# A two-layer transformer kernel: PSUM banks and order of the attention stage, and modulation in four column groups

### What does this kernel compute?

```python
mod = (silu(c) @ wmod).reshape(4, 6, 1, 256)          # c: (4, 256), wmod: (256, 1536)
sa, ca, ga, sb, cb, gb = (mod[:, i] for i in range(6))
ga = (2 * (ga >= 0) - 1) * maximum(abs(ga), 0.25)      # gb alike
h = layernorm(x) * (1 + ca) + sa
x = x + ga * attention(h)                              # 16 heads of 16, causal softmax
h = layernorm(x) * (1 + cb) + sb
x = x + gb * ffn(h)
# attention: rope on q and k; logits = q @ k.T / 4 + causal mask
#            out = softmax(logits) @ v; out @ wo.T
```

### What was edited?

Attention: `pv` uses bank 3 alone; the ring has banks 4 to 7. In the list of jobs beside the units, the maxima begin one step earlier and run on evenly, and `mT` comes one step earlier. `op` of the batch before stands after unit 2 instead of unit 1. Modulation: the four columns of `silu(c)` are padded with zeros to 32, and a `mod` job writes its 512 columns as four blocks of 32 rows and 128 columns, one below the other. VectorE's copies, the transposes and the gates work on 128 rows by 128 columns, and the gates are stored to DRAM by four transfers a layer instead of one. GpSimd clears the padded columns at the start.

```diff
--- before.py
+++ after.py
@@ -64,6 +64,7 @@
 XA1 = 2 * R1
 NVAL = 6
 NMX = NH // 4 + NH // 2
+MW = 32
 EPS = 1e-5
 SCALE = HD ** -0.5
 LORA = 16.0 / 64.0
@@ -141,12 +142,12 @@
         if b + 1 < B:
 
             steps = [[("stq", 0, 0)], [("stq", 0, 1)],
-                     [("stk", 0, i) for i in range(nk)], [("stq", 1, 0)],
-                     [("stq", 1, 1), 0], [("stk", 1, i) for i in range(nk)],
-                     [1, 2], [3], [4, 5], [6], [7, 8], [9], [10, 11], [], ["mT"], []]
+                     [("stk", 0, i) for i in range(nk)], [("stq", 1, 0), 0],
+                     [("stq", 1, 1), 1], [("stk", 1, i) for i in range(nk)] + [2],
+                     [3], [4, 5], [6], [7, 8], [9], [10, 11], [], ["mT"], [], []]
             if (L, b) == (0, 0):
                 steps = [[], [], [("stq", 0, 0)], [("stq", 0, 1), ("stk", 0, 0)], [("stq", 1, 0), 0], [("stq", 1, 1), 1],
-                         [("stk", 1, 0), 2], [3], [4, 5], [6], [7, 8], [9], [10, 11], [], ["mT"], []]
+                         [("stk", 1, 0), 2], [3, 4], [5], [6, 7], [8], [9, 10], [11], ["mT"], [], []]
             for step in steps[2 * u + 1 - first]:
                 if step == "mT":
                     job("mT", L, b + 1)
@@ -201,9 +202,9 @@
                 beside(L, b, u, True)
             if g and u % 2 == 0:
                 b2, q2 = (g - 2) // units, (g - 2) % units // 2
-                job("pv", L, b2, q2, banks=[3 + q2 // 2])
+                job("pv", L, b2, q2, banks=[3])
             if b < B:
-                if u == 1 and b > 0:
+                if u == 2 and b > 0:
                     job("op", L, b - 1)
                 beside(L, b, u, False)
 
@@ -364,7 +365,7 @@
     for half in range(2):
         job("mt", 1, half, banks=[6 + half])
     for L in range(2):
-        ring([5, 6, 7])
+        ring([4, 5, 6, 7])
         attention(L)
         if L == 0:
 
@@ -480,7 +481,7 @@
         down_high = sb("down_wide_high", [P, IC1, WIDE], F32R)
         sb("gate_bcast_end", [P, 3 * P], F32)
         modT = sb("modT", [P, 2, 8, B], F32)
-        scT = sb("silu_cT", [P, 2, DC, B], F32)
+        scT = sb("silu_cT", [P, 2, DC, MW], F32)
         stats = sb("stats", [P, TB, 6], F32)
         mv = sb("mean_var", [P, 8, TB, 2], F32)
         ve = sb("var_eps", [P, 8, TB], F32)
@@ -642,14 +643,13 @@
         mparts = mwide[:, :, 0:TB * 3 * NH].rearrange("p b (j s h) -> p b j s h", j=TB, s=3)
         mT, at = carve(arena, at, (2, S), BF16)
         mT = mT[0:KROWS]
-        gate4, at = carve(arena, at, (2, 2, D))
-        gate4 = gate4[0:B]
+        gate4, at = carve(arena, at, (2, 2, P))
         small["wo1"], at = carve(arena, at, (DC, D))
         gate[0], at = carve(arena, at, (B, D))
         assert at <= AR, at
 
         wmod, at = carve(wreg, 0, (2, DC, 6 * D))
-        modr = [carve(wreg, at + w, (6 * D,))[0] for w in (0, 6 * D)]
+        modr = [carve(wreg, at + w, (3, P))[0] for w in (0, 3 * P)]
 
         kt_at = qk_at + NH * S
         hid0, _ = carve(arena, kt_at + 2 * 2 * D, (2, 2 * S))
@@ -709,6 +709,7 @@
         vpad_ready, mhalf_ready = sem("vpad_ready"), sem("mhalf_ready")
         v_half = sem("value_half")
         rows_zeroed = sem("rows_zeroed")
+        columns_zeroed = sem("columns_zeroed")
         roped = sem("roped")
         parts_ready = sem("parts_ready")
         stack_ready = sem("stack_ready")
@@ -880,10 +881,14 @@
 
             def save_gates(L):
                 sp.wait_ge(gates_ready, L + 1)
-                sp.dma_start(gates_dram[L].rearrange("g b d -> b g d"), gate4[:, L, :, :]).then_inc(gates_saved, 16)
+                for half in range(2):
+                    for c in range(DC):
+                        rows = MW * (2 * half + c)
+                        sp.dma_start(gates_dram[L, half, :, c * P:(c + 1) * P],
+                                     gate4[rows:rows + B, L, half, :]).then_inc(gates_saved, 16)
 
             def spread_gates(L):
-                sp.wait_ge(gates_saved, 16 * (L + 1))
+                sp.wait_ge(gates_saved, 64 * (L + 1))
                 for half in range(2):
                     sp.dma_start(gate[half][:, :, :], gates_dram[L, half].unsqueeze(0).broadcast_to((P, B, D)))\
                         .then_inc(gate_landed, 16)
@@ -958,15 +963,17 @@
                     pe.wait_ge(silu_ready, L + 1)
                     need(pe, f"wmod{L}_{i}")
                     for c in range(DC):
-                        last = mm(pb[0:B, :], scT[:, L, c, :], wmod[:, L, c, i * 512:(i + 1) * 512],
-                                  start=c == 0, stop=c == DC - 1)
+                        for j in range(4):
+                            last = mm(pb[MW * j:MW * (j + 1), 0:P], scT[:, L, c, :],
+                                      wmod[:, L, c, i * 512 + j * P:i * 512 + (j + 1) * P],
+                                      start=c == 0, stop=c == DC - 1, skip_group_check=True)
                 elif kind == "mt":
                     L, half = key
                     need(pe, "identf")
                     after(pe, "mod", (L, 2 * half))
-                    for q, col in enumerate(range(3 * D * half, 3 * D * half + 4 * P, P)):
-                        last = nc.tensor.transpose(pb[:, q * B:(q + 1) * B], modr[L][0:B, col:col + P],
-                                                   small["identf"][0:B, 0:B])
+                    for q in range(1 + half):
+                        last = nc.tensor.transpose(pb[:, q * P:(q + 1) * P], modr[L][:, half + q, :],
+                                                   small["identf"][:, :])
                 elif kind == "xT":
                     L, half, b = key
                     st = step_of(*key)
@@ -1222,8 +1229,9 @@
         @block.scalar
         def _(act):
             need(act, "cT")
+            act.wait_ge(columns_zeroed, 1)
             for L in range(2):
-                nc.scalar.activation(scT[:, L, :, :], small["cT"][:, L, :, :], ACT.Silu).then_inc(silu_ready, 1)
+                nc.scalar.activation(scT[:, L, :, 0:B], small["cT"][:, L, :, :], ACT.Silu).then_inc(silu_ready, 1)
             for kind, key, banks in jobs:
                 pb = pt[:, banks[0], :] if banks else None
 
@@ -1515,17 +1523,18 @@
                 elif kind == "mod":
                     L, i = key
                     after_pe(dve, kind, key)
-                    vec.tensor_copy(modr[L][0:B, i * 512:(i + 1) * 512], pb[0:B, :]).then_inc(done[kind], 1)
+                    vec.tensor_copy(modr[L][:, i, :], pb[:, 0:P]).then_inc(done[kind], 1)
                 elif kind == "mt":
                     L, half = key
                     after_pe(dve, kind, key)
                     m = modT[:, L, 4 * half:4 * half + 4, :]
-                    link(vec.tensor_copy(m, pb[:, 0:4 * B].rearrange("p (q b) -> p q b", q=4)))
+                    columns = pb[:, 2 * MW * half:2 * MW * half + 4 * MW].rearrange("p (q b) -> p q b", q=4)
+                    link(vec.tensor_copy(m, columns[:, :, 0:B]))
                     vec.tensor_scalar(m[:, 2:4, :], m[:, 2:4, :], 1.0, None, ALU.add).then_inc(done[kind], 1)
                     if half:
 
-                        g = modr[L][0:B, :].rearrange("p (g k d) -> p g k d", g=2, k=3)[:, :, 2, :]
-                        a, s = tmp[0:B, :, :], gate4[:, L, :, :]
+                        g = modr[L][:, 1:3, :]
+                        a, s = tmp[:, :, 0:P], gate4[:, L, :, :]
                         link(vec.scalar_tensor_tensor(a, g, -1.0, g, ALU.mult, ALU.max))
                         vec.tensor_scalar(s, g, 0.0, 2.0, ALU.is_ge, ALU.mult)
                         link(vec.tensor_scalar(a, a, 0.25, None, ALU.max))
@@ -1881,6 +1890,7 @@
                 pool.wait_ge(zeroed, nzero[0])
                 gp.memset(vpad[q][:, 1, :, :], 0.0).then_inc(vpad_ready, 1)
 
+            gp.memset(scT[:, :, :, :], 0.0).then_inc(columns_zeroed, 1)
             gp.memset(mwide[:, :, :], 0.0).then_inc(rows_zeroed, 1)
             gp.memset(one_half[:, :, :], 0.0).then_inc(zeroed, 1)
             nzero[0] += 1
```

### What does the profiler show before the change?

The page is one execution under the profiler, slowest core; times in us unless marked ns, Lnnn a source line. Parts: engine busy times, 40 slices in busy tenths (PEclk is TensorE's granted clock), DMA queues, the critical chain, the costliest instruction groups (busy, mean ns, idle before and its releaser), DMA issues.

```text
span 712.4 us, 13612 instructions
## 1 busy us (share of the span) xinstructions
PE 641.2 (90%) x5008; PEld 519.7 (73%) x5008; DVE 486.2 (68%) x948; ACT 350.5 (49%) x613; POOL 288.2 (40%) x356
## 2 busy tenths in 40 slices
PE   7978989889999989999879898998897999999992
PEld 4456757668888767787758576787786899999992
DVE  3786576577665668467576756674895788888881
ACT  2343625355554443743628374344663556565661
POOL 2341211015444256334414342010365677777752
PEclk9979999999999999999999899999998999999997
DMA  8517000000000000000520000039665777777743
GB/s 292 154 57 314 2 1 2 2 1 2 1 1 1 0 1 1 1 1 0 182 101 17 1 17 1 17 122 368 223 226 184 246 190 206 205 198 197 190 104 82
DMA packets 22819, 69.70 MB, mean 98 GB/s; under 512 B 3918, under 2 KB 9438, under 8 KB 22226
## 3 DMA queue, kind: packets, MB, share of 16 engines
q0 software_dynamic: 9952, 31.92, 16.4%
q1 hardware_dynamic: 12802, 36.90, 14.7%
HBM read 52.02 MB, written 17.84 MB: 98 GB/s over the span
## 4 chain that ended last, share of the span: by engine, by line
PE 35%; DVE 16%; DMA 5%; issue 4%; ACT 4%; POOL 1%; SPq 0%; POOLq 0%; DVEq 0%; ACTq 0%
PE psum L1203 10%; PE psum L1101 4%; DVE gate_up L1807 3%; PE psum L1176 3%; PE psum L1066 3%; DMA lora_rows_dram<-lora_rows_out 3%; PE psum L987 2%; PE psum L1118 2%; DVE hidden_split L1823 1%; DVE lora_b_split L1784 1%; PE psum L996 1%; DVE arena L1600 1%; ACT arena L1231 1%; PE psum L1075 1%; PE psum L1208 1%
## 5 line engine op out<-in xcount | busy, mean ns | idle before, releaser
L1101 PE MATMUL psum<-hT_split,wgu_split 128*128 128x512 f32 x408 | 104.4, 407 | 1.6 <-issue 1.3
L1101 PEld LDWEIGHTS psum<-hT_split,wgu_split 128*128 128x128 f32 x408 | 77.1, 194 | 18.2 <-issue 2.4
L1313 ACT ACTIVATE arena<-psum 128x768 f32<-128x768 f32 x64 | 51.8, 809 | 77.2 <-PE psum L1048 76.9
L1231 ACT ACTIVATE arena<-psum 96x1024 bf16<-96x1024 bf16 (+4 forms) x80 | 62.6, 810 | 41.5 <-PE psum L987 24.5
L1932 POOL TENSOR_TENSOR wgu_split<-expert_weights,wgu_split 128x512 fp32r<-128x512 f32 (+1 forms) x34 | 43.8, 1289 | 92.8 <-ACT wgu_split L1349 92.8
L1579 DVE TENSOR_REDUCE arena<-psum 128x2 f32<-128x512 f32 (+1 forms) x96 | 60.9, 680 | 22.4 <-PE psum L1015 22.2
L1203 PE MATMUL psum<-down_wide_high,hidden_split 128*128 128x320 f32 x322 | 74.9, 319 | 0.1
L1118 PE MATMUL psum<-wd_split,hidden_split 128*128 128x256 f32 (+1 forms) x408 | 59.6, 296 | 1.0 <-DVE hidden_split L1697 1.0
L1905 POOL COPY arena<-arena 128x512 bf16<-128x512 bf16 x16 | 9.9, 617 | 115.0 <-DVE arena L1573 115.0
L1066 PE MATMUL psum<-arena 128*32 128x256 f32 (+1 forms) x1024 | 53.4, 354 | 2.7 <-ACT arena L1313 2.7
L1045 PE MATMUL psum<-arena 96*128 96x256 bf16 (+1 forms) x256 | 55.5, 254 | 0.0
(11 more groups left out here) (217 smaller groups left out, 1520.7 us busy)
## 6 DMA issues: line engine op xcount, KB each, us to landing
expert_weights<-in_wgu SPq DMA_DIRECT2D x1, 4224.0 KB, 13.8
lora_rows_dram<-lora_rows_out SPq DMA_DIRECT2D x8, 512.0 KB, 5.4
lora_b<-in_wb SPq DMA_DIRECT2D x8, 448.0 KB, 4.8
gate_rows_dram<-base_rows_out SPq DMA_DIRECT2D x8, 448.0 KB, 4.9
up_rows_dram<-base_rows_out SPq DMA_DIRECT2D x7, 448.0 KB, 2.8
expert_weights<-in_wmod SPq DMA_DIRECT2D x6, 512.0 KB, 7.0
expert_weights<-in_wd SPq DMA_DIRECT2D x1, 2176.0 KB, 18.5
expert_weights<-in_wbase SPq DMA_DIRECT2D x1, 1792.0 KB, 9.3
```

What stands on the lines that cost most here:

```text
L1101: last = mm(pb, wgs[:, n % 2, w, c, int(kind == "u"), :], hTs[:, d, c, :], start=t == 0, stop=t == len(terms) - 1)
L1231: nc.scalar.activation(dst, src, ACT.Copy).then_inc(done[kind], 1)
L1313: nc.scalar.activation(pr[n % 4], src, ACT.Exp, scale=SCALE).then_inc(done[kind], 1)
```

### How long did it take before?

| | before |
|---|---|
| median of 3 runs | 713.53 us |
| profiled execution, its own time | 714.25 us |
| its span | 712.4 us |
| granted TensorE clock, mean | 0.959 of full |
| TensorE busy | 641.2 us (90%) |
| VectorE busy | 486.2 us (68%) |
| ScalarE busy | 350.5 us (49%) |
| GpSimd busy | 288.2 us (40%) |

### What happened to the run time?

New time over old: 1.0074, so slower.

The changed kernel takes 716.38 us (median of 12 runs, 712.54 to 720.3), the kernel before beside it 710.92 us (median of 12, 708.35 to 717.62). The ratio is 1.0074, 95% interval 1.0046 to 1.0102: slower by 0.7%, where 702.5 us (695 to 710) and a gain of over 1% were forecast.

A forecast was written before the change was run, and what follows sets the result against it. TensorE, in order and not full, was taken as the engine everything waits for. 713.5 - 10.8 (half the attention waits) - 2 (modulation) + 1.3 (first batch) = 702; predicted 702.5 us, 695 to 710.

The forecast's parts named there:

- The list of waits as the cap, half of 21.6 us to come back.: Attention: TensorE's named waits, 21.6 us at most, are what the change can remove; half is counted as gain, 10.8 us.
- The transposition of the maxima comes half a unit earlier with its copy, so it should be ready.: Attention: first scores of a batch should no longer wait for the copy of the transposed maxima, 5.7 us at most.
- The output product: 2.8 us of waiting for the division to save.: Attention, both layers: the output product's waits for the division, 2.8 us of the 21.6 us that could go.
- Modulation: 2 us, at half the time per product.: Six modulation products of 1.8 to 1.9 us each: half the time in four column groups, 2 us off the kernel.
- The first product: Modulation product at the head of the kernel's chain: at half its time it gives about 1 us.
- The two said to give nothing: The first layer's next two modulation products, where the stacks wait for rope and GpSimd anyway: no gain.
- The three among the maxima: Three modulation products among the maxima: about 1 us together, since the reductions set the pace there.
- A loss of 1.3 us in the first batch, where the transposition follows the last maximum closely.: Very first batch: transposed maxima follow the last maximum after only a value product, a loss of perhaps 1.3 us.
- The rival named, "the waits are VectorE's own backlog and only move", 716 us.: Attention: extra bank only moves waits, tighter first batch and four gate stores add theirs, 716 us; no chance of its own.

### Why was the prediction wrong?

**The main cause.** Instead of a gain there was a loss of 0.7% (ratio 1.0074), because the score products for the maxima and the transposition of the maxima were moved one step earlier. With everything else changed and only that list put back, the kernel took 701.66 us, ratio 0.9884 (0.9852 to 0.9916). So the rest of the change gains 1.2%, and the move costs 1.9%. The waits of TensorE grow in three places.

1. *The reductions.* With the fourth ring bank and the old steps TensorE waits 5.4 us for reductions in attention, with the new steps 11.5 us, and that whether the output product, the first maxima or the transposition is put back or not (11.5, 11.9 and 11.5 us). With the old three banks the steps made no such difference, 13.1 us with the old and 12.0 with the new: what the earlier steps take is what the fourth bank gives. In the changed kernel VectorE does this, 391 to 402 us (start, duration, instruction):

```profile
391.51 0.69 DVE L1569 TENSOR_TENSOR arena<-arena 128x512 f32<-128x512 f32 x1 [2.25 <-ACT arena L1239]
...
394.82 0.43 DVE L1582 CAST arena<-arena 128x512 bf16<-128x512 f32 x1
395.17 1.88 DVE L1588 TENSOR_REDUCE arena<-psum 128x2 f32<-128x512 f32 x3
396.96 1.74 DVE L1609 RECIPROCAL arena<-psum 128x256 f32<-128x256 f32 x1
398.74 0.42 DVE L1610 TENSOR_TENSOR arena<-psum,arena 128x256 f32<-128x256 f32 x1
399.08 3.07 DVE L1588 TENSOR_REDUCE arena<-psum 128x2 f32<-128x512 f32 x5
```

Rope holds it for 3.7 us, three reductions for 1.9, the division for 2.2, and then five reductions stand in line. TensorE's side of the same stretch:

```profile
394.18 0.39 PE L1022 MATMUL psum<-arena 96*128 96x256 bf16 x2
395.90 0.28 PE L1017 MATMUL psum<-arena,c_identb 128*128 128x256 bf16 x1 [1.34 <-DVE arena L1588]
...
399.82 0.39 PE L1017 MATMUL psum<-arena,c_identb 128*128 128x256 bf16 x1 [1.85 <-DVE arena L1588]
400.00 0.63 PE L1022 MATMUL psum<-arena 96*128 96x256 bf16 x2
```

TensorE stands still for 1.34 and 1.85 us, since the ring's banks hold score products that VectorE hasn't reduced yet. With the old steps the same place in the trace has waits of 0.33 and 1.32 us:

```profile
389.46 0.28 PE L1017 MATMUL psum<-arena,c_identb 128*128 128x256 bf16 x1 [0.33 <-DVE arena L1588]
...
393.38 0.28 PE L1017 MATMUL psum<-arena,c_identb 128*128 128x256 bf16 x1 [1.32 <-DVE arena L1588]
```

The list is even in steps, but VectorE's other work isn't. With the old steps one maximum stands right behind rope and one right behind the division, with the new steps two at each place. That this is why the waits return is read from the order of the jobs; no run moved these maxima alone.

2. *The copy of the keys.* The first maxima need the transposed keys that ScalarE copies out of PSUM. Before, a whole step lay between. Now the maxima follow right behind, and in this stretch of the changed kernel ScalarE has an exponential and two such copies to do first (TensorE, then ScalarE):

```profile
376.68 1.50 PE L1003 MATMUL psum<-c_identb,arena 128*96 128x128 bf16 x24
379.66 0.38 PE L1017 MATMUL psum<-arena,c_identb 128*128 128x512 bf16 x1 [1.47 <-ACT arena L1239]
```

```profile
376.88 0.81 ACT L1321 ACTIVATE arena<-psum 128x768 f32<-128x768 f32 x1 [0.46 <-PE psum L1055]
377.59 1.92 ACT L1239 ACTIVATE arena<-psum 96x1024 bf16<-96x1024 bf16 x2
```

This is 5.9 us in all. Putting only the first three maxima back removed it and gave 0.7% (ratio 1.0001). It also explains why the output product mattered: after unit 1 it stands exactly between the transposed keys and the first maximum, 2 us of TensorE work in which ScalarE copies. With the product back there the wait was 1.5 us and the ratio 0.9994. Without the new steps the product's move is neutral: the banks' 0.9914 times the modulation's 0.9976 make 0.989, and with the moved product beside them 0.9884 was measured. The 2.8 us of waits for the division went, and the waits for the exponential before a `T` job were 3.7 us instead of the 1.1 with the banks alone.

3. *The transposition.* It used to stand between the last `T` job of a batch and the first of the next. Now it stands ahead of the last one, nothing is left between the two `T` jobs, and the second waits for the exponential. With the old steps and then with the new ones:

```profile
398.57 0.28 PE L1030 MATMUL psum<-c_identb,arena 128*66 128x128 bf16 x2
399.99 0.27 PE L1046 MATMUL psum<-arena,c_identb 128*128 128x256 bf16 x1 [1.14 <-ACT arena L1239]
```

```profile
409.63 0.27 PE L1046 MATMUL psum<-arena,c_identb 128*128 128x256 bf16 x1 [0.95 <-ACT arena L1321]
```

At this place one wait takes the other's, 0.95 us for 1.14. Over both layers the waits for the exponential are 7.8 us instead of 1.0 before, those for the split 2.3 instead of 0, those for the copy of the maxima 0 instead of 5.7. Putting the transposition back gave 0.5% (ratio 1.0020, 3.8 us), but these waits together fell by only 1.4 us. The mean granted clock over its runs was 0.9635 against 0.9595 in the changed kernel, by which I estimate up to 0.0040 x 711 = 2.8 us; that this is the rest isn't shown.

**Where the time lies.** These are the spans of three profiled executions, cut where TensorE starts the first and the last value product of each layer (us):

| stretch | before | changed | changed, old steps |
|---|---|---|---|
| up to the first value product | 51.4 | 45.8 | 48.0 |
| attention, first layer | 102.9 | 102.2 | 96.7 |
| between the attention stages | 197.0 | 198.6 | 196.6 |
| attention, second layer | 113.2 | 115.6 | 109.1 |
| behind the last value product | 247.9 | 253.2 | 251.0 |
| whole span | 712.4 | 715.4 | 701.4 |

Against the same kernel with the old steps, the changed one loses 5.5 and 6.4 us in the two attention stages, which is where the waits are. Against the kernel before it looks different: at the last value product the changed kernel is still 2.3 us ahead, and it loses 5.3 us behind it, among jobs that the change doesn't touch. TensorE has the same 1376 recorded matmuls there, in the kernel before and in the changed one:

```profile
464.50:712.40 247.90, 222.69 (x1376) 198.97 (x1376) 181.92 (x312) 131.92 (x238) 137.84 (x134) 0.97 0.67 197
```

```profile
462.18:715.40 253.22, 227.79 (x1376) 202.98 (x1376) 182.07 (x312) 131.97 (x238) 137.59 (x134) 0.95 0.65 193
```

It is busy 5.1 us longer with them, at a granted clock of 0.95 instead of 0.97. So the earlier steps explain why the gain of the bank didn't come, and in these two executions the changed kernel falls behind the old one by a lower clock in the last stage. What lowered it there isn't shown, and one profile of each kernel doesn't tell whether it does so in every execution.

**Point by point.**

- *The list of waits as the cap, half of 21.6 us to come back.* For the bank this was right: the fourth ring bank alone took 7.7 us from the 13.1 us of waits for reductions and 0.9% from the time (702.99 us).
- *"The transposition of the maxima comes half a unit earlier with its copy, so it should be ready."* This is the step that failed. The wait for that copy did go, 5.7 us before and 0 after. But the earlier steps were counted as free. They moved products closer to what they need (keys, split, exponential) or further into VectorE's busy stretch: 5.7 us of waits for one copy went, 5.9 us for the keys' copy, 2.3 us for the split and 6.8 us for the exponential came (2.0 of these with the output product's move), and the 7.7 us that the bank had saved shrank to 1.6.
- *The output product: 2.8 us of waiting for the division to save.* That wait went, and with the old steps others of the same size came. With the new steps the product had been hiding another copy, so its move cost 0.8%.
- *Modulation: 2 us, at half the time per product.* The first product went from 1.88 to 0.81 us, the five others to about a third (3.60 to 1.08 us for two, 1.88 to 0.65 for one). The two said to give nothing give 0.5 us: TensorE's lead is 1.8 us ahead of them and 2.3 us behind the wait for GpSimd that follows. The three among the maxima give more than the 1 us forecast: the lead is 3.9 us at the next transposition and 5.6 us at the first value product. With the modulation alone changed 1.6 us of it are left at the end (707.84 us), near the 2 forecast. Over those runs the mean granted clock is 0.9604 against 0.9635 before, by which I estimate up to 0.0031 x 708 = 2.2 us; the rest of the difference isn't explained, and what lowers the clock wasn't tried.
- *A loss of 1.3 us in the first batch, where the transposition follows the last maximum closely.* The transposition waits 0.8 us for the split there.
- *The rival named, "the waits are VectorE's own backlog and only move", 716 us.* It gave the time, in part by luck: it meant 2.5 us more than the 713.5 us on record, and 5.5 us more than the 710.92 us beside it were measured. Its reason holds for the new steps and not for the bank, which alone cut these waits to 5.4 us.

What stays open: the three costs overlap. The separate returns are 0.8% (output product back), 0.7% (first maxima back) and 0.5% (transposition back), and the first two are largely the same wait. If those of the first maxima and of the transposition simply add up, 0.7% of the 1.9% are left for the reductions, an estimate; no run moved them alone. Nor is it explained why the modulation brings 1.1% beside the changed attention (1.0183 without it, 1.0074 with it) and 0.2% alone. In the traces of these two kernels the waits for reductions, keys, exponential and split are the same to within 0.1 us each.

**The clock.** After the two waits above TensorE goes slower: the 256-column products take 0.42 us instead of 0.27 and start 0.21 us apart instead of 0.11, and the value product of 32 matmuls takes 2.79 us instead of 1.51:

```profile
396.25 0.27 PE L1046 MATMUL psum<-arena,c_identb 128*128 128x256 bf16 x1
...
400.43 0.42 PE L1046 MATMUL psum<-arena,c_identb 128*128 128x256 bf16 x1
...
402.28 2.79 PE L1073 MATMUL psum<-arena 128*32 128x256 f32 x32
```

The granted clock, the column after the five engines' busy times, was 1.00 from 396 to 397 us and 0.50 here:

```profile
400.43:405.00 4.57, 4.57 (x44) 2.66 (x42) 2.47 (x7) 0.81 (x1) 1.26 (x2) 0.50 0.00 0
```

In the whole of 340 to 480 us it is 0.95 in the changed kernel and 0.98 with the old steps:

```profile
340.00:480.00 140.00, 120.86 (x1302) 91.95 (x1301) 80.97 (x194) 68.42 (x107) 34.62 (x52) 0.95 0.15 53
```

```profile
340.00:480.00 140.00, 127.24 (x1321) 96.48 (x1319) 85.58 (x195) 70.62 (x112) 31.90 (x46) 0.98 0.22 81
```

The kernel before has 0.95 there too, so this is clock that the gain should have brought and not clock lost against it. The two levels are 2.4 and 1.2 GHz. The Trainium skill ("TensorE: Matmul & The Clock Gate", "A second HAM failure mode: psum-queue depth-cycling") says that a kernel that cycles through PSUM banks and idles briefly between groups of matmuls loses clock that way; the rows here agree, 0.27 us going to 0.42 behind waits of 1.34 and 1.85 us. Over all runs the mean clock was 0.9692 with the banks alone against 0.9635 before. That the waits are what lowers the clock is argued from this order of events and not tested by itself.

### What carries over to other kernels?

Before moving a job earlier in an in-order list, look at two distances: how much work then lies between it and the job that produces its input, and what its consumer engine is doing at the new place. An even pace of issue is no gain when the consumer's other work is lumpy; jobs that seem to be in the way may be the filler that hides a copy. When a change bundles a deeper ring with a new order, time them apart: here the ring was worth 0.9% and the order took 1.9%. And cut two profiles at the same jobs before explaining a difference by the stage that was changed; here part of it lay behind that stage.

### What was not expected of the hardware?

Two waits of TensorE, 1.34 and 1.85 us with about 2 us of work between them, were followed by products at half the granted clock. At the same place with the old steps the waits were 0.33 and 1.32 us, and the value product behind them took its full-speed 1.51 us.

And half the clock can cost nothing. The last value product of a layer waits for the exponential for 3.1 and 2.7 us in the changed kernel and 1.6 and 1.1 before. The last two value products of the second layer, before and in the changed kernel:

```profile
458.86 2.70 PE L1066 MATMUL psum<-arena 128*32 128x256 f32 x32
...
464.50 1.51 PE L1066 MATMUL psum<-arena 128*32 128x256 f32 x32 [1.07 <-ACT arena L1313]
```

```profile
456.53 1.51 PE L1073 MATMUL psum<-arena 128*32 128x256 f32 x32
...
462.18 2.79 PE L1073 MATMUL psum<-arena 128*32 128x256 f32 x32 [2.66 <-ACT arena L1321]
```

Before, the first of the two ran at half clock, 2.70 us against 1.51, and still they start 5.64 us apart before and 5.65 us in the changed kernel. In both, ScalarE's exponential stands behind the router's small functions, which wait for VectorE, so a TensorE that gets there sooner only waits longer. The kernel in which only the list of steps was changed shows the same 3.1 and 2.7 us.
